# Graph network with attention over edges: a shift product with 128-row operands, attention with one root per chunk and a shorter lag, and a reordered q/k/v prologue

**Profile.** The page is one execution under the profiler, slowest core; times in us unless marked ns, Lnnn a source line. Parts: engine busy times, 40 slices in busy tenths (PEclk is TensorE's granted clock), DMA queues, the critical chain, the costliest instruction groups (busy, mean ns, idle before and its releaser), DMA issues. The chain is left out here.

```text
span 1949.2 us, 28536 instructions
## 1 busy us (share of the span) xinstructions
PE 1704.2 (87%) x7231; PEld 1203.9 (62%) x7231; DVE 1579.8 (81%) x3603; ACT 853.0 (44%) x2066; POOL 879.3 (45%) x850
## 2 busy tenths in 40 slices
PE   2676775699999589999999999999579999999994
PEld 1232321577777378888888888888346666666663
DVE  5788874588888778888888888888589999999992
ACT  2334431344444222222222222222148888888885
POOL 3346342333333034343434343433246777767653
PEclk9778677799999889999999999999779999999997
DMA  7999885566565345555555655564377788878761
GB/s 238 323 324 323 298 275 187 178 208 205 207 205 205 136 151 205 212 203 214 200 215 199 215 199 215 199 215 169 132 247 243 262 271 265 271 268 273 264 210 48
DMA packets 218135, 432.65 MB, mean 222 GB/s; under 512 B 27983, under 2 KB 67414, under 8 KB 218069
## 3 DMA queue, kind: packets, MB, share of 16 engines
q1 hardware_dynamic: 167204, 262.83, 38.9%
q0 software_dynamic: 50864, 169.12, 25.6%
HBM read 257.91 MB, written 181.68 MB: 226 GB/s over the span
## 5 line engine op out<-in xcount | busy, mean ns | idle before, releaser
L1292 ACT ACTIVATE qkv_x<-qkv_z,qkv_nmr,qkv_rstd 128x512 f32<-128x512 f32 (+1 forms) x79 | 64.4, 816 | 432.3 <-DVE qkv_nmr L1355 432.3
L852 PE MATMUL bank<-gather_xg,gather_same 128*128 128x512 f32 x198 | 145.7, 832 | 99.1 <-DVE gather_same L583 97.7
L487 POOL DMA_INDIRECT gather_xg<-in_x,kept_edge_index x99 | 134.2, 1356 | 158.9 <-PE bank L852 133.5
L1012 POOL DMA_INDIRECT node_ag<-agg_dram,convolve_node_index x79 | 101.8, 1289 | 193.3 <-ACT node_mean_row L1026 175.9
L1234 POOL TENSOR_TENSOR qkv_rstd<-qkv_veps,qkv_minus_half 128x1 f32<-128x1 f32 (+1 forms) x79 | 43.4, 550 | 317.9 <-DVE qkv_veps L1350 317.9
L1500 POOL DMA_INDIRECT out_dram<-attend_res,kept_edge_index x99 | 112.1, 1132 | 103.4 <-DMA out_dram<-attend_res,kept_edge_index 51.0
L801 ACT ACTIVATE gather_agg<-bank 128x512 f32<-128x512 f32 x99 | 59.0, 596 | 199.0 <-PE bank L852 115.1
L852 PEld LDWEIGHTS bank<-gather_xg,gather_same 128*128 128x128 f32 x198 | 38.4, 242 | 153.1 <-DVE gather_same L583 120.9
L1482 POOL DMA_INDIRECT attend_kve<-kv_dram,kept_edge_index x99 | 102.1, 1031 | 51.6 <-PE bank L1621 24.1
L1478 POOL DMA_INDIRECT attend_qx<-qx_dram,kept_edge_index x99 | 102.2, 1033 | 39.4 <-issue 31.2
L257 PE MATMUL bank<-kept_w_o_hi,attend_hi 128*128 128x512 f32 x396 | 116.4, 416 | 0.0
(11 more groups left out here) (280 smaller groups left out, 4821.3 us busy)
## 6 DMA issues: line engine op xcount, KB each, us to landing
kv_dram<-qkv_kvo SPq DMA_DIRECT2D x78, 512.0 KB
agg_dram<-gather_agg SPq DMA_DIRECT2D x99, 256.0 KB, 5.1
gather_xs<-in_x SPq DMA_DIRECT2D x78, 256.0 KB, 5.0
node_xt<-in_x SPq DMA_DIRECT2D x78, 256.0 KB
y_dram<-node_y SPq DMA_DIRECT2D x78, 256.0 KB, 2.0
qkv_yb<-y_dram SPq DMA_DIRECT2D x78, 256.0 KB
qkv_xc<-in_x SPq DMA_DIRECT2D x78, 256.0 KB, 3.4
qx_dram<-qkv_xb SPq DMA_DIRECT2D x78, 256.0 KB, 2.0
```

Of the source, the lines that this page charges most:

```text
L487: pool.indirect_dma_start(out=xg[s.slot][:, :], out_offset=None, in_=x, in_offset=bass.IndirectOffsetOnAxis(ap=edge_index[:, s.n, 0:1], ax ...
L852: pe.matmul(at(sums, s)[:, :], same[s.slot][:, :], xg[s.slot][:, :], start=True, stop=True).then_inc(summed, 1)
L1012: pool.indirect_dma_start(out=ag[s.slot][:, :], out_offset=None, in_=agg_dram, in_offset=bass.IndirectOffsetOnAxis(ap=node_index[:, s.n:s. ...
```

**Old kernel.**

- time, median of 3 runs: 1946.68 us (1945.68 to 1949.26)
- profiled execution, its own time: 1951.01 us
- its span: 1949.2 us
- busy over the span: TensorE 87%, VectorE 81%, ScalarE 44%, GpSimd 45%
- granted TensorE clock, mean: 0.93
- convolution stage, 440 to 520 us: busy: TensorE 80.00 us, VectorE 68.31, ScalarE 38.88, GpSimd 27.82 of 80
- q/k/v prologue: VectorE's wait that a bias load ends at 677.83 us: 2.52 us
- attention, first clear of a row on VectorE: starts at 1396.25 us
- attention, first product on VectorE: starts at 1415.35 us
- attention, 1500 to 1700 us: busy: TensorE 97.4%, VectorE 96.0%, ScalarE 84.2%, GpSimd 71.6%
- last scatter: issued at 1941.16 us

**Reference program.**

```python
# first layer, convolution branch (batchnorm of x is folded into weights and a shift)
xn = _batchnorm(x, norm1_g, norm1_b)
agg = segment_sum(xn[src], dst) / max(degree, 1)
conv_out = relu(agg @ W_conv + b_conv)
y = conv_out + h_attn + x                     # h_attn only in the first 32 rows
x = _layernorm(x + _batchnorm(y, norm2_g, norm2_b))

# second layer, on the same edges
q = x @ Wq.T + bq
k, v = split(x @ Wkv.T + bkv)
a = einsum('ehc,ehc->eh', q[dst], k[src]) / sqrt(64)      # 8 heads of 64
p = exp(a - segment_max(a, dst)[dst])
o = segment_sum(p[..., None] * v[src], dst) / segment_sum(p, dst)
x = _layernorm(x + o @ Wo.T + bo)
```

**Change tried.** In the convolution the two operands of the shift product get 128 rows: the ones are a full 128x128 tile, and the shift stands in rows 0 and 1 of a tile whose other rows are zero. In attention, index columns for row 0 of a chunk point to node 0 for both gathers, so rows are gathered there too and the 18 clears of rows go; the inverse root is taken in each chunk, four chunks behind; the normalization stands five chunks behind (before: eight) and the scatter six (before: nine). VectorE's first chunks are ordered anew, and ScalarE executes one exponential at the stage's entry. In the q/k/v prologue the waits for the biases stand later on VectorE and GpSimd, ScalarE copies the first turned tile before it normalizes the second, and VectorE takes the low part of the first before the scaled mean of the second.

```diff
@@ -230,8 +230,8 @@
         split["conv"] = (sb("w_conv_hi", [P, KC, D], F32R), sb("w_conv_lo", [P, KC, D], F32R))
-        shift_rows = sb("shift_rows", [2, D], F32R)
-        ones_two = sb("ones_two", [2, P], F32R)
+        shift_rows = sb("shift_rows", [P, D], F32R)
+        ones_all = sb("ones_all", [P, P], F32R)
         degree, has_edge, inv_degree = sb("degree", [P, TILES]), sb("has_edge", [P, TILES]), sb("inv_degree", [P, TILES])
@@ -300,6 +300,7 @@
             ident_ready, pad_ready, folded_ready, counters = sem("ident_ready"), sem("pad_ready"), sem("folded_ready"), sem("counters")
+            row_zero = sem("row_zero")
             edges_float, win_turned, cols_ready, table_step = sem("edges_float"), sem("win_turned"), sem("cols_ready"), sem("table_step")
@@ -325,7 +326,7 @@
             minus_half = sb("minus_half", [P, KC])
-            shift_hi, shift_lo, shift_first = sb("shift_hi", [2, D], F32R), sb("shift_lo", [2, D], F32R), sb("shift_first", [2, D])
+            shift_hi, shift_lo, shift_first = sb("shift_hi", [2, D], F32R), sb("shift_lo", [2, D], F32R), sb("shift_first", [P, D])
             totals_ready, affine, root, row_scaled, hi_folded, lo_folded, shifted, shift_step = (
@@ -527,6 +528,7 @@
                     dve.memset(x_sq_sum[:, :], 0.0).then_inc(sum_cleared, 1)
+                    dve.memset(shift_first[:, :], 0.0).then_inc(sum_cleared, 1)
                     dve.wait_ge(edges_loaded, 32)
@@ -552,7 +554,7 @@
                     dve.tensor_tensor(index_f[:, :, 1], dcol[:, :], below[0][:, :], ALU.add).then_inc(table_step, 1)
-                    dve.memset(index_f[:, :, 2], 0.0).then_inc(table_step, 1)
+                    dve.tensor_tensor(index_f[:, :, 2], scol[:, :], below[1][:, :], ALU.add).then_inc(table_step, 1)
                     dve.scalar_tensor_tensor(last_f[:, :], not_last[:, :], BIG, dcol[:, :], ALU.mult, ALU.add).then_inc(table_step, 1)
@@ -569,6 +571,7 @@
                     dve.wait_ge(table_step, 13)
+                    dve.memset(edge_index[0:1, :, 1:3], 0).then_inc(row_zero, 1)
                     dve.wait_ge(places_ready, 4)
@@ -750,11 +753,11 @@
-                        dve.wait_ge(shift_step, 1)
+                        dve.wait_ge(shift_step, 2)
                         dve.tensor_tensor(shift_lo[:, :], bank[1][0:2, :], shift_hi[:, :].bitcast(F32), ALU.subtract).then_inc(shift_step, 1)
-                        dve.tensor_scalar(shift_first[:, :], shift_hi[:, :].bitcast(F32), identity[0:2, 0:1], None, ALU.mult).then_inc(shift_step, 1)
-                        dve.wait_ge(shift_step, 3)
-                        dve.scalar_tensor_tensor(shift_rows[:, :], shift_lo[:, :].bitcast(F32), identity[0:2, 1:2], shift_first[:, :], ALU.mult, ALU.add).then_inc(shift_step, 1)
+                        dve.tensor_scalar(shift_first[0:2, :], shift_hi[:, :].bitcast(F32), identity[0:2, 0:1], None, ALU.mult).then_inc(shift_step, 1)
+                        dve.wait_ge(shift_step, 4)
+                        dve.scalar_tensor_tensor(shift_rows[0:2, :], shift_lo[:, :].bitcast(F32), identity[0:2, 1:2], shift_first[0:2, :], ALU.mult, ALU.add).then_inc(shift_step, 1)
@@ -793,7 +796,9 @@
                     act.wait_ge(pad_ready, 1)
-                    act.activation(ones_two[:, :], ones[0:2, :], ACT.Copy)
+                    act.activation(ones_all[:, :], ones[:, :], ACT.Copy)
+                    act.wait_ge(sum_cleared, 3)
+                    act.activation(shift_rows[:, :], shift_first[:, :], ACT.Copy).then_inc(shift_step, 1)
@@ -1054,7 +1059,7 @@
                         wait_before(pe, biased, s, 2)
-                        pe.matmul(at(acc, s)[0:r, :], ones_two[:, 0:r], shift_rows[:, :], start=True, stop=False)
+                        pe.matmul(at(acc, s)[0:r, :], ones_all[:, 0:r], shift_rows[:, :], start=True, stop=False)
                         pe.wait_ge(lo_ready, s.n + 1)
@@ -1220,7 +1225,6 @@
                     pool.wait_ge(affine, 8)
-                    pool.wait_ge(biases, 48)
@@ -1239,6 +1243,7 @@
                     shift_x(first[2])
+                    pool.wait_ge(biases, 48)
@@ -1298,8 +1303,8 @@
                     normalize(Step(RING, 0, 0))
+                    copy_hi(Step(RING, 0, 0))
                     normalize(Step(RING, 0, 1))
-                    copy_hi(Step(RING, 0, 0))
@@ -1330,8 +1335,6 @@
-                    dve.wait_ge(biases, 48)
-
                     def residual(s):
@@ -1373,10 +1376,12 @@
-                    for n in range(2):
-                        residual(Step(RING, 0, n))
-                        scaled_mean(Step(RING, 0, n))
+                    residual(Step(RING, 0, 0))
+                    scaled_mean(Step(RING, 0, 0))
+                    residual(Step(RING, 0, 1))
                     take_lo(Step(RING, 0, 0))
+                    scaled_mean(Step(RING, 0, 1))
+                    dve.wait_ge(biases, 48)
@@ -1402,9 +1407,7 @@
             RING, DEPTH, AHEAD = 12, 6, 5
-            LAG = 9
-            ROOTS = 3
-            assert CHUNKS % ROOTS == 0 and DEPTH % ROOTS == 0
+            LAG = 6
             same = [sb(f"same{i}", [P, P]) for i in range(DEPTH)]
@@ -1426,6 +1429,7 @@
             squares = sb("squares", [P, D])
+            warm = sb("warm", [1, 1])
             z_sum = [sb(f"z_sum{i}", [P, 1]) for i in range(DEPTH)]
@@ -1433,15 +1437,15 @@
             res = [sb(f"res{i}", [P, D]) for i in range(3)]
-            minus_half = sb("minus_half", [P, ROOTS])
+            minus_half = sb("minus_half", [P, 1])
             same_loaded, apart_loaded = sems("same_loaded", DEPTH), sems("apart_loaded", DEPTH)
...
                 sem(n) for n in ("z_ready", "nmean_ready", "squared", "veps_ready", "rstd_ready", "nmr_ready", "res_ready"))
-            (cleared, rows_cleared, passed, pe_passed, qk_ready, score_ready, score_turned, scoreT_ready, upto_ready, peak_ready,
+            (cleared, passed, pe_passed, qk_ready, score_ready, score_turned, scoreT_ready, upto_ready, peak_ready,
              below_ready, probT_ready, prob_turned, pv_ready, summed, inverted, o_ready, carried, score_carried) = (sem(n) for n in (
-                 "cleared", "rows_cleared", "passed", "pe_passed", "qk_ready", "score_ready", "score_turned", "scoreT_ready", "upto_ready", "peak_ready",
+                 "cleared", "passed", "pe_passed", "qk_ready", "score_ready", "score_turned", "scoreT_ready", "upto_ready", "peak_ready",
                  "below_ready", "probT_ready", "prob_turned", "pv_ready", "summed", "inverted", "o_ready", "carried", "score_carried"))
@@ -1480,18 +1484,14 @@
                         pool.indirect_dma_start(out=at(kve, s)[:, :], out_offset=None, in_=kv_dram[0:N, :],
-                                                in_offset=bass.IndirectOffsetOnAxis(ap=edge_index[:, s.n, 0:1], axis=0),
+                                                in_offset=bass.IndirectOffsetOnAxis(ap=edge_index[:, s.n, 2:3], axis=0),
                                                 bounds_check=limit, oob_is_err=False).then_inc(at(kv_got, s), 16)
-                    def inverse_roots(s):
-
-                        if s.slot % ROOTS != ROOTS - 1:
-                            return
-                        last = s.slot % DEPTH
-                        cols = slice(last - ROOTS + 1, last + 1)
+                    def inverse_root(s):
+                        c = s.slot % DEPTH
                         wait_before(pool, res_ready, s, DEPTH)
                         pool.wait_ge(veps_ready, s.n + 1)
-                        pool.tensor_tensor(rstd[:, cols], veps[:, cols], minus_half[:, 0:ROOTS], ALU.pow).then_inc(rstd_ready, ROOTS)
+                        pool.tensor_tensor(rstd[:, c:c + 1], veps[:, c:c + 1], minus_half[:, :], ALU.pow).then_inc(rstd_ready, 1)
@@ -1504,22 +1504,16 @@
                     for n in range(AHEAD):
-                        pool.wait_ge(rows_cleared, DEPTH + n + 1)
                         gather(Step(RING, 0, n))
...
                     pool.wait_ge(cleared, DEPTH + 1)
-                    pool.wait_ge(rows_cleared, DEPTH + RING)
                     for n in range(CHUNKS + LAG):
                         staged(CHUNKS, Step(RING, n // RING, n % RING), (
-                            (gather, AHEAD), (inverse_roots, -5), (scatter, -LAG)))
+                            (gather, AHEAD), (inverse_root, -4), (scatter, -LAG)))
                     wait_all(pool, scattered, CHUNKS, RING)
...
                 def _(dve):
-                    for i in range(DEPTH):
-                        dve.memset(kve[i][0:1, :], 0.0).then_inc(rows_cleared, 1)
-                    for i in range(RING):
-                        dve.memset(qx[i][0:1, :], 0.0).then_inc(rows_cleared, 1)
                     dve.memset(scoreT[0][:, 0:1], -FAR).then_inc(score_carried, 1)
@@ -1582,12 +1576,18 @@
-                    for n in range(3):
-                        for part in (multiply_qk, add_qk):
-                            part(Step(RING, 0, n))
```

(16 more changed lines are left out.)

**Forecast.** Three stages were taken as bounded differently, the convolution by TensorE, which has no idle time there. Gains of 28 + 3 + 12.5 + 8.7 + 4 = 56 us from 1946.7 gave 1890.5 us, range 1879 to 1914.

**Effect.** Faster: a run takes 2.7% less time than it did.

The changed kernel takes 1894.87 us (median of 4 runs, 1891.55 to 1896.63) against 1946.18 us before (median of 4): 51.3 us less, a ratio of 0.973 with a 95% interval of 0.9712 to 0.9748. The forecast was 1890.5 us in a range from 1879 to 1914.

A forecast was written before the change was run, and what follows sets the result against it.

The forecast's parts named there:

- The shift product: Convolution: the small 2-row operand causes gaps of 0.17 and 0.20 us; 0.37 us a tile on 79 tiles, about 28 us.
- The entry of attention: Attention's start: without GpSimd's 7.56 us wait for VectorE's row clears, the first product moves from 1415.35 to near 1402, 12.5 us.
- The end: Attention's end: scatters stand in a row; a lag of 6 instead of 9 leaves three fewer behind the last product, 8.7 us.
- The q/k/v prologue: Start of the q/k/v stage: VectorE's 2.52 us wait for the last bias goes, plus an early copy; 3 us.
- The pace of attention: Attention's chunks: VectorE's waits for the normalized row, 11.6 us in 380, go with the shorter lag; perhaps 4 us reach the end.
- The rival that did not come: Attention: GpSimd, with a root per chunk, becomes the limit; 99 chunks lengthen by 0.6 us, ending near 1950 us; slower 0.02.

**Why the prediction was right, and which of its terms were off.**

**The outcome.** The change takes 51.3 us of 1946.2. The main cause is the shift product of the convolution: giving its two operands 128 rows in place of 2, and nothing else, took the kernel before from 1946.5 to 1917.8 us, 28.7 us or 56% of the gain. The rest, by the stretches of the two profiles, is the entry of attention (10.0 us), its end (7.3), the q/k/v prologue (3.1) and the pace of attention (1.5). The forecast was 1890.5 us (its five terms add up to 56.2 us), 4.4 us under the measured 1894.9: three terms were too large, by 2.5, 1.4 and 2.5 us, and the largest one was 0.7 to 1.7 us too small.

**The shift product, forecast 28 us, measured 28.7 alone and 29.7 between its milestones in the changed kernel.** The step was right: TensorE was busy in every slice of that stage, so what it loses in gaps is time; a stage next door showed the same transposes followed by a 128-row product with no such gap; and VectorE's 3.3 us a tile left room under a period of 3.4 us. The period over 77 tiles went from 3.79 to 3.42 us, and VectorE rose from 68.3 to 75.7 us busy in 80, near its own limit. The sum of 0.37 us a tile was right, and its parts were not: the forecast had 0.17 us going ahead of the shift product and 0.20 us behind it. Measured are 0.16 us ahead (0.52 to 0.36) and 0.12 us behind (0.43 to 0.31), and the missing 0.1 us came from inside the next four matmuls, which hand over to the four after them 0.91 to 0.93 us after their start in place of 1.01 to 1.03. That the parts made up for each other was luck. The forecast put the cause down to a small operand, and that was loosely said: with 64 rows the period stayed at 3.79 us, with 96 it was 3.41 us (one run each). The gap depends on which side of a step between 64 and 96 rows the matmul falls, not on how small it is. The Trainium skill, page TensorEngine Tiling (Array Packing), section Tiling Modes, says that a change of tiling mode drains TensorE and lists 64-row and 32-row modes; the runs agree with it, at 0.37 us for one narrow matmul between wide ones.

**The entry of attention, forecast 12.5 us, measured 10.0.** This term was over-sized by 2.5 us. The forecast moved the first product from 1415.35 to 1402, 5.5 us after the first gather could be issued at 1396.5; that is 13.35 us, of which its sum took 12.5. The product came 11.3 us earlier (7.8 us behind VectorE's first instruction of the stage in place of 19.1): it started 7.0 us after the start of the first gather's issue (1356.28 to 1363.24), as VectorE can start only 4.6 us after the issue of the k/v gather, which stands behind that of the q gather. Then chunks come at the pace at which GpSimd issues two gathers for each: VectorE waits another 1.45 us before the second product. Before, both stood hidden behind VectorE's clears. With the clears put back in the changed kernel the first values came at 26.2 us into the stage in place of 16.5, so 9.7 us hang on the clears. The new order of the first chunks and the early exponential gave 0.3 us together while the clears were there: the order put ScalarE's last copy of the first scores 1.1 us later, and the table load of 1.28 us no longer stood behind it. What each is worth without the clears was not tried.

**The end, forecast 8.7 us, measured 7.3.** The chain was read rightly: each scatter waits for the landing of the one before it, 2.9 us a step, and three fewer stand behind the last product. With lag and roots put back, the last scatter stood 17.5 us behind the last residual row in place of 10.1. The missing 1.3 us is the phase of the chain. With a root in each chunk, GpSimd waits 3.15 us for ScalarE's variance, makes the root in 0.57 us and only then scatters, so the first scatter of the final run of them is issued 1.1 us after the last residual row starts (1872.69 against 1871.56), where before it was issued 0.1 us ahead of it (1923.50 against 1923.64). That the root's wait sets this phase is read from the timeline; a run with the short lag and the old roots was not made.

**The q/k/v prologue, forecast 3 us, measured 3.1.** From the stage's first VectorE instruction to TensorE's first product it took 23.9 us before and 20.8 after. VectorE's wait of 2.52 us for the bias is gone from the timeline. These edits were not run alone; from the sum of y to the last k/v result it took 725.5 to 728.5 us in the four profiled kernels without them and 722.5 to 723.8 in the three with them.

**The pace of attention, forecast 4 us, measured 1.5.** This step failed in its mechanism. The forecast took VectorE's 11.6 us of waits ahead of the residual to be waits for the normalized row, as the table of waits names it, and thought that a shorter lag would end them. The releaser was read rightly for the kernel before, but it was one of two. The residual of a chunk waits for the normalized row of six chunks before, whose buffer it takes, and for its own chunk's product on TensorE. In the kernel before the two ended together:

```profile
1741.77 1.08 PE L257 MATMUL bank<-kept_w_o_hi,attend_lo 128*128 128x512 f32 x4
...
1742.05 0.82 ACT L1690 ACTIVATE attend_res<-attend_z,attend_nmr,attend_rstd 128x512 f32<-128x512 f32 x1
...
1742.96 0.69 DVE L1596 SCALAR_TENSOR_TENSOR attend_z<-bank,attend_qx 128x512 f32<-128x512 f32 x1 [0.18 <-ACT attend_res L1690]
```

The product ends at 1742.85 and the row at 1742.87; this row is the very one that the residual needs (the 56th, for the 62nd residual). So with the row out of the way, the product holds the residual just as long. That is what happened. In the changed kernel the row needed had been normalized 15 us before (it started at 1685.34 and took 0.81, three rows before the one shown here), and the wait is still 0.18 us:

```profile
1699.90 1.08 PE L257 MATMUL bank<-kept_w_o_hi,attend_lo 128*128 128x512 f32 x4
...
1700.18 0.81 ACT L1691 ACTIVATE attend_res<-attend_z,attend_nmr,attend_rstd 128x512 f32<-128x512 f32 x1
...
1701.10 0.69 DVE L1596 SCALAR_TENSOR_TENSOR attend_z<-bank,attend_qx 128x512 f32<-128x512 f32 x1 [0.18 <-ACT attend_res L1691]
```

The last four matmuls of the product end at 1700.98 and the ScalarE row at 1700.99, 0.01 us apart, though the ends of matmuls are modelled; the residual starts at 1701.10. Here TensorE is the releaser, and ScalarE's row, which belongs to a chunk that this residual does not wait for, only ends beside it. So the waits stayed at 11.5 us in 400. A wait for TensorE in a stage that TensorE limits doesn't go away with a lag. Putting lag and roots back returned 1.3 of the 1.5 us, and from the first residual row to the last the profiled kernels took 482.2 or 482.3 us with the longer lag (five) and 481.0 or 481.1 with the shorter (two). VectorE's waits ahead of all 99 residuals, for ScalarE and TensorE together, fell from 23.6 to 22.1 us. Which of the two edits did this, and how, stays open.

**The rival that did not come.** The forecast's way to a slower kernel was GpSimd as the new limit of attention. Its busy share there rose from 71.6% to 81% (80.82 us in 1600 to 1700), but the stretch of the 99 chunks got no longer: GpSimd still had 19 us of 100 left, and its waits for the landing of a scatter, 33.3 us in 380 before, came to 1.7 us in 400.

**Not settled.** The profiled executions also differ by 7.8 us in the gather stage ahead of all this. The end of that stage lay anywhere from 350.9 to 360.3 us in seven profiled kernels, a little earlier in those with the new index columns, and the medians need nothing from it (51.6 us from the other stretches against 51.3). Whether a small part of it belongs to the change stays open.

**What to carry to other kernels.**

In a stage where TensorE has no idle time, look at the starts of consecutive matmuls, not at their durations: a single matmul with 2 or with 64 rows between 128-row ones cost 0.37 us here, more than the 0.23 us of a matmul, and filling its operands with zeros to 96 or 128 rows removed that; in the run with that edit alone the gap's full 28 us reached the total. Attention still has one product of 8 rows a chunk (L1613), whose weight load stands idle for 0.76 us before it; what that costs there was not tried. A small setup (row clears of 0.91 us each) ahead of a stage's first gather is paid in full until the landing of the gather takes over as the limit, so subtract that landing from what the setup seems to cost. And before putting a gain on ending a wait, list every semaphore that the instruction waits on and look in the timeline when each was met: the one named in the table is only the last.

**What the hardware showed that was not expected.**

- The step in the cost of a narrow matmul lies between 64 and 96 rows: over 77 tiles the period is 3.79 us with 2 rows, 3.79 with 64, 3.41 with 96 and 3.42 with 128 (one profiled run each with 64 and 96).
- About a quarter of that cost does not stand directly beside the narrow matmul: the four matmuls after it take 0.1 us longer to hand over to the next four (1.01 to 1.03 us against 0.91 to 0.93).
- An inverse root on GpSimd costs about the same for one column as for three: 0.96 us at the median for one in attention, 0.89 us for three before, both 128 partitions high. The same one-column instruction takes 0.57 us at the end of the stage and 0.55 us in the q/k/v stage; why was not tried. So 99 single roots took 88.6 us of GpSimd, where 33 triple ones took 34.1 us.
- At the entry of attention the reader of the first k/v gather started 4.6 us after the end of its issue, and in the final run of scatters each started 1.9 to 2.0 us after the end of the issue of the one before.
